# Attended columns turned on VectorE in blocks of 32 and projected inside the loop; slot numbers of the one-hots read from PSUM

### Which function is being tuned?

```python
# ffn: per group g of 4, pick 128 query rows and 64 key rows by a router, attend among them, scatter back
q_top, q_idx = jax.lax.top_k(q_logits, NQ)      # NQ = 128
queries = x[bidx, q_idx]
kv_top, kv_idx = jax.lax.top_k(kv_logits, NK)   # NK = 64
key_values = x[bidx, kv_idx]
...
# attn: 16 heads of 8, T = 1024, C = 128
scores = jnp.einsum('bhtd,bhsd->bhts', q, k) / jnp.sqrt(jnp.float32(D))
scores = jnp.where(causal[None, None], -jnp.inf, scores)
att = jax.nn.softmax(scores, axis=-1)
y = jnp.einsum('bhts,bhsd->bhtd', att, v)
y = y.transpose(0, 2, 1, 3).reshape(B, T, C)
return y @ W_proj.T
```

### Which lines change?

Attention: a finished unit is turned by VectorE straight from PSUM in 32x32 blocks (queries to partitions within each block), divided, and, once all four head groups of a 512-query chunk are in, turned back in 32x32 blocks into YT; the transposes on TensorE and ScalarE's copies of YT are gone. Chunks 0, 1 and 2 are projected and added to X inside the loop, three steps after the unit at which their bank is free; only chunk 3 is left for the end. Routed attention: 1..128 is put in PSUM bank 6 by a matmul with the identity, VectorE compares from there, and it makes the key columns of tiles 4, 9 and 14 too, so that GpSimd and ScalarE make 13 instead of 16.

```diff
@@ -115,11 +115,13 @@
+KEYS_DVE = (4, 9, 14)
+KEYS_ACT = [t for t in range(NT) if t not in KEYS_DVE]
...
@@ -271,15 +273,15 @@
-        v = carve(head + [("P", 3 * HG * HALF), ("yT", 2 * HALF), ("Y", NT * D), ("tmp", 2 * P),
+        v = carve(head + [("P", 3 * HG * HALF), ("yq", 2 * HALF), ("yn", QC * HALF), ("YT", B * T), ("tmp", 2 * P),
-        yT = v["yT"].rearrange("p (i q) -> p i q", i=2)
-        Y = v["Y"].rearrange("p (t d) -> p t d", t=NT)
-        YT = v["P"][:, 0:B * T]
+        yq = v["yq"].rearrange("p (i q) -> p i q", i=2)
+        yn = v["yn"].rearrange("p (i q) -> p i q", i=QC)
+        YT = v["YT"]
-        rc = v["rc"].rearrange("p (i t h) -> p i t h", i=2, t=4)
+        rc = v["rc"].rearrange("p (i n) -> p i n", i=2)
...
@@ -355,6 +357,12 @@
         ENDS = [n + 1 for n, x in enumerate(STEPS) if x[4]]
         UNIT = [sum(x[4] for x in STEPS[:n]) for n in range(len(STEPS) + 1)]
 
+        UNITS = B * NHG * QC
+        ADD_AT = [QC * NHG - 2, QC * NHG, UNITS - 2, UNITS - 1]
+        PROJECT_AFTER = [min(ENDS[u] + 3, len(STEPS) - 1) for u in ADD_AT[:-1]]
+        AP_BANK = [6 + u % 2 for u in ADD_AT]
+        assert ENDS[ADD_AT[0]] < ENDS[ADD_AT[0] + 1] and UNIT[-1] == UNITS
+
         stacked = lambda b, hg: "stack_1" if b else f"stack_0{hg}"
 
         block = ctx.enter_context(nc.Block())
@@ -494,11 +502,11 @@
                     nc.gpsimd.tensor_copy(T_[:, :, b, :, NK:KEYS],
                                           nullqk[:, :].rearrange("p (g h o) -> p g h o", g=G, o=1)).then_inc(sem("nullk", i), 1)
                 pool.wait_ge(*at("posTs", i, 1))
-                for t in range(NT):
-                    if t >= 8:
-                        pool.wait_ge(*at("Sk", i, t - 7))
+                for n, t in enumerate(KEYS_ACT):
+                    if n >= 8:
+                        pool.wait_ge(*at("Sk", i, n - 7))
                     j, r = spot(t)
-                    nc.gpsimd.tensor_tensor(KD[:, t % 8], iota1[:, 0:NK].unsqueeze(1).broadcast_to([P, G, NK]),
+                    nc.gpsimd.tensor_tensor(KD[:, n % 8], iota1[:, 0:NK].unsqueeze(1).broadcast_to([P, G, NK]),
                                             posT[:, j, r + G:r + 2 * G].unsqueeze(2).broadcast_to([P, G, NK]),
                                             ALU.subtract).then_inc(sem("kdiff", i), 1)
                 pool.wait_ge(sem("null_in"), 48)
@@ -779,9 +787,14 @@
                     dve.wait_ge(sem("folds"), 2 * G + 2)
                 for t in range(NT):
                     j, r = spot(t)
+                    if t in KEYS_DVE:
+                        nc.vector.tensor_tensor(
+                            S[:, t // TB, t % TB, G * NQ:].rearrange("p (g s) -> p g s", g=G),
+                            ps[:, 6, 0:NK].unsqueeze(1).broadcast_to([P, G, NK]),
+                            posT[:, j, r + G:r + 2 * G].unsqueeze(2).broadcast_to([P, G, NK]), ALU.is_equal)
                     nc.vector.tensor_tensor(
                         S[:, t // TB, t % TB, 0:G * NQ].rearrange("p (g s) -> p g s", g=G),
-                        iota1.unsqueeze(1).broadcast_to([P, G, NQ]),
+                        ps[:, 6, 0:P].unsqueeze(1).broadcast_to([P, G, NQ]),
                         posT[:, j, r:r + G].unsqueeze(2).broadcast_to([P, G, NQ]), ALU.is_equal
                         ).then_inc(sem("S", i), 1)
 
@@ -1195,28 +1208,31 @@
                     dve.wait_ge(*at("scr", i, 16 * 4 * len(SAME) * B))
                     for b in range(B):
                         row_maxima(b)
-                for u in range(UNIT[-1]):
-                    b, hg, qc = u // (NHG * QC), u // QC % NHG, u % QC
-                    dve.wait_ge(*at("pvs", i, ENDS[u]))
-                    if u >= 2:
-                        dve.wait_ge(*at("yTt", i, u - 1))
-                    nc.vector.tensor_copy(yT[:, u % 2, :], ps[:, 6 + u % 2, :]).then_inc(sem("yT", i), 1)
-                    dve.wait_ge(*at("yTt", i, u + 1))
-                    src = ps[:, 6 + u % 2, :].rearrange("p (t h c) -> p t h c", t=4, h=HG)
-                    link(nc.vector.reciprocal(rc[:, u % 2], src[:, :, :, AD]))
-                    t0 = TB * b + 4 * qc
-                    nc.vector.tensor_tensor(
-                        Y[:, t0:t0 + 4, HG * AD * hg:HG * AD * (hg + 1)].rearrange("p t (h d) -> p t h d", h=HG),
-                        src[:, :, :, 0:AD], rc[:, u % 2].unsqueeze(3).broadcast_to([P, 4, HG, AD]), ALU.mult
-                        ).then_inc(sem("Y", i), 1)
-                for c in range(NC):
+                def add_projected(c):
                     dve.wait_ge(*at("aproj", i, c + 1))
                     xs = X[:, 4 * c:4 * c + 4, :]
-                    nc.vector.tensor_tensor(xs, xs, ps[:, 4 + c, :].rearrange("p (t d) -> p t d", t=4), ALU.add
+                    nc.vector.tensor_tensor(xs, xs, ps[:, AP_BANK[c], :].rearrange("p (t d) -> p t d", t=4), ALU.add
                                             ).then_inc(sem("x_chunk"), 1)
                     dve.wait_ge(*x_of(i + 1, c))
                     if i < last:
                         row_stats(c, i + 1)
+
+                for u in range(UNIT[-1]):
+                    b, hg, qc = u // (NHG * QC), u // QC % NHG, u % QC
+                    dve.wait_ge(*at("pvs", i, ENDS[u]))
+                    nc.vector.transpose(yq[:, u % 2, :], ps[:, 6 + u % 2, :]).then_inc(sem("yq", i), 1)
+                    dve.wait_ge(*at("yq", i, u + 1))
+                    src = yq[:, u % 2, :].rearrange("p (n c) -> p n c", c=32)
+                    link(nc.vector.reciprocal(rc[:, u % 2], src[:, :, AD]))
+                    ins = nc.vector.tensor_tensor(
+                        yn[:, qc, :].rearrange("p (n c) -> p n c", c=32)[:, :, AD * hg:AD * (hg + 1)],
+                        src[:, :, 0:AD], rc[:, u % 2].unsqueeze(2).broadcast_to([P, HALF // 32, AD]), ALU.mult)
+                    if hg == NHG - 1:
+                        link(ins)
+                        c = QC * b + qc
+                        nc.vector.transpose(YT[:, HALF * c:HALF * (c + 1)], yn[:, qc, :]).then_inc(sem("YT", i), 1)
+                    if u in ADD_AT:
+                        add_projected(ADD_AT.index(u))
 
             nc.vector.memset(zeroone[:, 0, :], 0.0)
             nc.vector.memset(zeroone[:, 1, :], 1.0).then_inc(sem("once"), 1)
@@ -1313,18 +1329,19 @@
                                          ).then_inc(sem("folded"), 1)
                 preload(ACT.Exp)
 
-                def keys_one_hot(t):
-
-                    act.wait_ge(*at("kabs", i, t + 1))
-                    nc.scalar.activation(S[:, t // TB, t % TB, G * NQ:], KD[:, t % 8].rearrange("p g s -> p (g s)"),
+                def keys_one_hot(n):
+
+                    t = KEYS_ACT[n]
+                    act.wait_ge(*at("kabs", i, n + 1))
+                    nc.scalar.activation(S[:, t // TB, t % TB, G * NQ:], KD[:, n % 8].rearrange("p g s -> p (g s)"),
                                          ACT.Relu, scale=-1.0, bias=warm[:, 0:1]).then_inc(sem("Sk", i), 1)
 
-                for t in range(NT):
-                    act.wait_ge(*at("kdiff", i, t + 1))
-                    nc.scalar.activation(KD[:, t % 8], KD[:, t % 8], ACT.Abs).then_inc(sem("kabs", i), 1)
-                    if t:
-                        keys_one_hot(t - 1)
-                keys_one_hot(NT - 1)
+                for n in range(len(KEYS_ACT)):
+                    act.wait_ge(*at("kdiff", i, n + 1))
+                    nc.scalar.activation(KD[:, n % 8], KD[:, n % 8], ACT.Abs).then_inc(sem("kabs", i), 1)
+                    if n:
+                        keys_one_hot(n - 1)
+                keys_one_hot(len(KEYS_ACT) - 1)
                 for b in range(B):
                     act.wait_ge(*at("gather", i, b + 1))
                     nc.scalar.activation(XQ[:, b, :], ps[:, 2 * b, :], ACT.Copy)
@@ -1448,9 +1465,6 @@
                         src = ps[:, 2 * (k % 3):2 * (k % 3) + 2, 0:n * len(us)].rearrange("p r (u n) -> p r u n", u=len(us))
                         dst = Pa[:, s_ % 3, 2 * us[0]:2 * us[-1] + 2, 0:n].rearrange("p (u r) n -> p r u n", r=2)
                         nc.scalar.activation(dst, src, ACT.Exp, scale=AD ** -0.5).then_inc(sem("exp", i), 1)
-                for c in range(NC):
-                    act.wait_ge(*at("YTp", i, c + 1))
-                    nc.scalar.activation(YT[:, HALF * c:HALF * (c + 1)], ps[:, c, :], ACT.Copy).then_inc(sem("YT", i), 1)
 
             def moe(i):
                 before = kinds[:i].count("moe")
@@ -1648,6 +1662,9 @@
                                      start=(e == 0), stop=(e == ET - 1))
                     ins.then_inc(sem("folds"), 1)
                     pe.wait_ge(sem("folded"), 2 * G)
+                if i == 0:
+                    pe.wait_ge(sem("centred"), 3)
+                mm(ps[:, 6, 0:P], ident, iota1, start=True, stop=True)
                 pe.wait_ge(*at("pos", i, 2))
                 pe.wait_ge(sem("once"), 2)
```

(40 more changed lines are left out.)

### Where does the old version spend its time?

The page is one execution under the profiler, slowest core; times in us unless marked ns, Lnnn a source line. Parts: engine busy times, 40 slices in busy tenths (PEclk is TensorE's granted clock), DMA queues, the critical chain, the costliest instruction groups (busy, mean ns, idle before and its releaser), DMA issues. The chain is left out here.

```text
span 811.8 us, 13446 instructions
## 1 busy us (share of the span) xinstructions
PE 641.5 (79%) x4710; PEld 468.1 (58%) x4710; DVE 459.0 (57%) x1401; ACT 441.7 (54%) x847; POOL 336.2 (41%) x422
## 2 busy tenths in 40 slices
PE   6879777479999998049877599999729758999990
PEld 3757574222222224036567589999628747999980
DVE  7894859931111115985747545556556783555572
ACT  5565534579999995536544444444424373444440
POOL 1173343203332221256150657765431046677553
PEclk9689999569999999559998789999959967999996
DMA  8220000668000000002000576667330028666654
GB/s 327 95 73 35 1 2 0 207 213 305 6 2 1 2 1 1 1 4 104 1 1 8 148 252 217 214 190 203 110 103 1 1 63 291 209 217 194 192 162 161
DMA packets 36470, 87.60 MB, mean 108 GB/s; under 512 B 5169, under 2 KB 20145, under 8 KB 35377
## 3 DMA queue, kind: packets, MB, share of 16 engines
q1 hardware_dynamic: 31280, 76.13, 28.5%
q0 software_dynamic: 5120, 10.58, 4.6%
HBM read 69.75 MB, written 16.94 MB: 107 GB/s over the span
## 5 line engine op out<-in xcount | busy, mean ns | idle before, releaser
L1959 PE MATMUL ps<-arena 128*128 128x256 f32 (+1 forms) x768 | 156.8, 356 | 2.3 <-issue 1.2
L1505 ACT ACTIVATE arena<-ps,arena 128x256 f32<-128x256 f32 (+1 forms) x192 | 84.1, 438 | 129.1 <-issue 76.5
L1959 PEld LDWEIGHTS ps<-arena 128*128 128x128 f32 x768 | 129.9, 196 | 19.0 <-issue 3.4
L1450 ACT ACTIVATE arena<-ps 128x1024 f32<-128x1024 f32 (+2 forms) x160 | 135.8, 957 | 4.0 <-PE ps L1854 2.6
L975 DVE SCALAR_TENSOR_TENSOR arena<-ps,arena 128x256 f32<-128x256 f32 (+1 forms) x192 | 84.3, 440 | 82.3 <-ACT arena L1505 80.4
L611 POOL DMA_INDIRECT yd<-arena,wqk x80 | 78.6, 983 | 68.5 <-DVE arena L997 57.5
L575 POOL DMA_INDIRECT arena<-xs,wqk x80 | 77.6, 970 | 31.4 <-issue 15.2
L563 POOL TENSOR_SCALAR_AFFINE_SELECT arena<-arena 128x512 f32<-128x512 f32 x64 | 40.6, 635 | 111.8 <-ACT arena L1450 111.8
L1871 PE MATMUL ps<-arena 128*32 128x512 f32 (+3 forms) x768 | 83.3, 506 | 2.7 <-DVE arena L1208 1.6
L1970 PE MATMUL ps<-arena 128*128 128x128 f32 x640 | 79.5, 275 | 2.0 <-DVE arena L997 2.0
L1970 PEld LDWEIGHTS ps<-arena 128*128 128x128 f32 x640 | 75.2, 192 | 2.5 <-issue 2.4
(11 more groups left out here) (297 smaller groups left out, 1184.6 us busy)
## 6 DMA issues: line engine op xcount, KB each, us to landing
arena<-in_wall SPq DMA_DIRECT2D x48, 836.0 KB, 4.6
arena<-slots SPq DMA_DIRECT2D x2, 2048.0 KB, 7.2
arena<-scr_q SPq DMA_DIRECT2D x8, 512.0 KB, 6.6
arena<-scr_k SPq DMA_DIRECT2D x8, 512.0 KB, 7.7
arena<-yd SPq DMA_DIRECT2D x8, 512.0 KB, 5.5
xs<-Xn SPq DMA_DIRECT2D x8, 260.0 KB, 5.2
scr_q<-arena SPq DMA_DIRECT2D x4, 384.0 KB, 4.4
scr_k<-arena SPq DMA_DIRECT2D x4, 384.0 KB, 4.0
```

The costliest lines, as they stand in the source:

```text
L1450: nc.scalar.activation(dst, src, ACT.Exp, scale=AD ** -0.5).then_inc(sem("exp", i), 1)
L1505: nc.scalar.activation(sl[:, k % 3, 0:rows], ps[:, k % 3, 0:rows], ACT.Silu, bias=raw[:, slot, EW_BA + f:EW_BA + f + 1]).then_inc(sem("sil ...
L1959: ins = mm(ps[:, bank, 0:rows], raw[:, slot, w + P * f:w + P * (f + 1)], xTt[:, j % 2, 0:rows], start=True, stop=True)
```

### What were the times without the change?

| what | before |
|---|---|
| median of three runs | 814.76 us |
| the profiled execution: its own time, its span | 813.59 us, 811.8 us |
| busy share of the span: TensorE, VectorE, ScalarE, GpSimd | 79%, 57%, 54%, 41% |
| softmax loop, 176 to 310 us: exps of ScalarE, idle before them | 130.6 us, 2.5 us |
| first exit from attention: last unit's copy starts, last chunk's statistics end | 310.76 us, 323.0 us |
| gather of the second routed attention: first one-hot starts, last gather matmul starts | 354.41 us, 373.2 us |
| gather of the first routed attention: first one-hot starts, first copy of the first half's result | 44.64 us, 62.26 us |
| ScalarE on one tile of key columns (absolute value, relu) | 0.42 us, 0.49 us |
| gather matmuls of one tile, from start to start, when nothing is waited for | 0.70 us |
| the same, first tiles of the second gather, at a lower granted clock | 1.28 us |

### Faster or slower?

New time over old: 0.9832, so faster.

| | before | after |
|---|---|---|
| median | 814.49 us (4 runs, 813.77 to 816.13) | 801.04 us (4 runs, 799.70 to 802.47) |
| ratio, with its 95% interval | | 0.9832 (0.9809 to 0.9856) |
| the profiled execution: its own time, its span | 813.59 us, 811.8 us | 801.41 us, 799.5 us |
| busy: TensorE, VectorE, ScalarE, GpSimd | 641.5, 459.0, 441.7, 336.2 us | 626.7, 448.7, 430.7, 319.2 us |

A forecast was written before the change was run, and what follows sets the result against it. ScalarE's exps were taken to pace the softmax loop, TensorE's queue the exit and TensorE the gathers' end. Gains of 1.0 + 5.4 + 7.6 = 14.0 us gave 800.8 us, between 796.5 and 806.5 us.

The forecast's parts named there:

- 1.0 us in the softmax loop: Softmax loop: taking 64 transposes off TensorE and putting 12 projections in gives back 1 us; VectorE's longer work is hidden.
- 5.4 us at the exit from attention: Exit from attention: with only chunk 3 left, the router logits end near 319.3 instead of 324.7.
- 7.6 us in the two gathers: Both gathers: TensorE ends about 3.6 us earlier in the second and 4 us in the first, 7.6 us together.
- the price of ScalarE's key tiles: Gathers: ScalarE's 13 tiles of key columns at 0.91 us take 11.8 us.
- the bound on what the loop can give back: Softmax loop: ScalarE's exps set the pace with 2.5 us idle, so little more than part of that can be gained.
- four tiles slow at first: Gathers: TensorE takes 0.70 us a tile, with four tiles slow at first.
- The price of a compare: Gathers: 0.69 us from an add with one PSUM operand; 16 compares and three key compares take 12.2 us instead of 16.0.
- the last unit held back by chunk 2's statistics: Exit: the last add starts near 314.2, perhaps delayed 0.4 us by chunk 2's statistics.
- The 5.2 us: Exit: the next sub-layer's transposes and router logits, behind the last projection in TensorE's queue, take some 5.2 us together.
- The forecast's way to a slower kernel: Compares from PSUM still take 1.0 us, projections delay exps over 4 us, exit gives under 2 us: about 819 us; slower 0.02.

### Why the prediction came out right, and where it did not

The forecast was 800.8 us, between 796.5 and 806.5 us, from 1.0 us in the softmax loop, 5.4 us at the exit from attention and 7.6 us in the two gathers. Measured were 801.04 us, from 814.49 us. Two steps behind it failed, the price of ScalarE's key tiles and the bound on what the loop can give back; in the loop and at the exit the sizes came out by misses that cancel.

**The main cause** is in two halves. In the two gathers (from the first one-hot to the first matmul on the gathered rows) VectorE's compares, which make the one-hots of the queries, and GpSimd's subtractions, the first step for the keys, no longer hold each other up: a compare fell from 1097 to 681 ns and a subtraction from 1057 to 612 ns, and the gathers from 20.1 us each to 16.2 and 17.1 us. With the compares reading SBUF again both were back at 1096 and 1057 ns, and the gathers took 18.2 us each; with the same compares reading SBUF but waiting until GpSimd was done, they took 681 and 616 ns. In attention, from the first exp to VectorE's first use of the next router logits, 155.2 us became 148.9 us, because finished units are turned on VectorE and not by TensorE and ScalarE: with all projections moved back behind the loop the same stretch was still 148.8 us, in a second trace 149.5 us.

**The gathers, 7.6 us forecast, 6.9 us in the traces.** That TensorE would end up setting the pace at 0.70 us a tile, four tiles slow at first in the second gather, came true. The first gather gave 3.9 us (4.0 forecast). The second gave 3.0 us (3.6 forecast), and its slow tiles are not the reason: they took 5.3 us, near the forecast's four at 1.28 us, and from the first gather matmul to the start of the last it was 13.6 us, against 13.5 us for four tiles at 1.28 and twelve at 0.70 us. What is left lies ahead of the first gather matmul. It started 2.2 us behind the first one-hot, when ScalarE's first key columns were in, and the forecast gave no figure for that. The price of a compare, 0.69 us taken from an add with one operand in PSUM, was near the measured 0.68 us, but with starts 0.62 us apart VectorE's 19 compares took 10.7 us and not 12.2. The forecast tied this price to the PSUM operand alone, did not say why a compare had needed 1.0 us before, and did not have GpSimd's subtractions getting faster. The source is not the reason: an SBUF compare undisturbed takes the same. The Trainium skill (SBUF — State Buffer, "Who interferes with whom") says that a VectorE instruction with two SBUF inputs contends with a GpSimd instruction that reads SBUF, and that one with at most one SBUF input, outside the 2-port modes, does not. The runs agree, with 1096 against 681 ns.

**The split of the key columns.** This step failed. The forecast counted on ScalarE's 13 tiles at 0.91 us in 11.8 us, so that 13 tiles instead of 16 mattered. ScalarE did a tile every 0.71 us: the 0.91 us added two instructions' lengths, where their starts are closer. With all 16 tiles of key columns on GpSimd and ScalarE the gathers took 14.8 and 16.2 us, with the split, in another run at a like clock, 14.8 and 16.3 us. The three key compares on VectorE bring nothing once the PSUM operand is there; without it they saved 1.8 us a gather (18.2 us, against 20.1 us before).

**The loop, 1.0 us forecast, 1.0 us measured, for a reason that was wrong.** The step that failed was "the loop can give back little more than part of that idle time", 2.5 us. With no projection inside, the loop took 134.4 us (135.1 us in a second trace) instead of 138.2 us: turning on VectorE is worth 3.9 us (3.2 us). Part of it was never shown as idle time: the same 160 exps covered 135.8 us before and 133.7 us there, as the records of consecutive exps overlap more, and the widest of them start 0.903 instead of 0.914 us apart at the median. The runs do not separate what gave this, the transposes off TensorE or the PSUM bank that comes free at once with the turn: before, TensorE waited seven times for VectorE's division to free it, 1.6 us in total, and after not at all. The three projections in the loop then cost 2.9 us of this (2.1 us in a second pair of traces; three further traces with the projections inside have a loop of 136.5 to 136.8 us), as ScalarE waits for TensorE five times for 4.7 us instead of twice for 2.2 us. The forecast had the balance and neither of its two sides, which is luck.

**The exit, 5.4 us forecast, 5.3 us measured, and half of it paid elsewhere.** The exit runs from the last exp to VectorE's first use of the logits. Read rightly were the one chunk left and the last unit held back by chunk 2's statistics (0.9 us, 0.4 us forecast). But the last add came 6.1 us behind the last exp, where the forecast has 5.2 to 5.6 us, and transposes and logits took 4.1 us behind the last projection, where it has 5.2 us: two misses that cancel. The 5.2 us was too long mostly because of the clock. The forecast read the last logits as 18 small matmuls in about 1.9 us; the row has 10 in 1.82 us (12 in 1.93 us in the whole trace), at a granted clock of 0.50. In the kernel after, the clock was 1.00 there and 12 took 1.38 us; in the trace with the compares reading SBUF it was 0.50 for part of that way, and transposes and logits took 5.4 us. Nor did the logits end the exit: VectorE last waited for ScalarE's square root for the row statistics, queued behind the copy of chunk 3's transposes.

The 5.3 us hangs on that clock. In three traces of kernels with the same attention code the granted clock fell to 0.50 behind the last projection, the first twelve transposes took 2.3 to 2.8 us instead of 1.5, and the exit was 12.9 us instead of 11.7. To credit the whole gain to the change's early projections was wrong, too. With all four adds behind the loop the exit was 14.5 us, already 2.5 us shorter than the 17.0 us before, mostly because from the start of the last unit's copy or turn to the first add it is 2.0 us instead of 4.1 us. The other 2.8 us, which the early projections do save there, they cost in the loop, or most of it (2.9 and 2.1 us).

**The other side.** The forecast's way to a slower kernel had two conditions. Compares that still take 1.0 us with a PSUM operand did not come: all 32 took between 680 and 692 ns. Projections that hold up the exps by more than 4 us were closer to the truth: it was 2.1 to 2.9 us.

### What carries over to other kernels?

When two engines show the same odd length side by side, here 1.10 and 1.06 us for 512 and 256 elements, look for one of their instructions that ran alone: the shortest compare of the kernel before took 691 ns. If VectorE then has two SBUF operands while GpSimd reads SBUF, put one of them into PSUM: here a compare went from 1.10 to 0.68 us and a subtraction from 1.06 to 0.61 us.

On an engine that is busy almost throughout, "idle before" is not the most that can be won: here the exps had 2.5 us of it, and the loop without its projections became 3.9 us shorter. Compare the distance between starts with and without a late partner, and price work that moves into the loop in the same way, not at zero because other engines are idle there.

A total alone can mislead by its spread. The kernels with three projections inside the loop and with all four behind it seemed 2.9 us apart when measured on different occasions and, on one chip, were 1.3 us apart the other way. The stretch in which they differ had spoken against the 2.9 us before, with 148.9 against 148.8 us.

### What did the runs show that was not expected?

Stretches with the same instructions differ between executions. The first one-hot starts between 43.3 and 48.7 us; in the kernel with 48.7 us TensorE had a granted clock of 0.75 up to there, in the one with 43.3 us 0.88. The gathers of identical code took 14.8, 16.2, 16.2 and 17.4 us for the first and 16.3 to 17.1 us for the second. The first twelve transposes behind the last projection of attention, in the kernel after and in the one whose compares read SBUF again, took:

```profile
309.12 1.47 PE L1572 MATMUL ps<-consts,X 128*128 128x128 f32 x12
...
310.74 2.73 PE L1572 MATMUL ps<-consts,X 128*128 128x128 f32 x12
```

In the second the granted clock was 0.50 from 310.8 to 313.4 us, in the first it was 1.00. In linear attention, which the change does not touch, the first projections ran at a granted clock of 0.65 before and 0.50 after, here in three stretches of the kernel after:

```profile
590.00:594.50 4.50, 1.54 (x12) 0.95 (x10) 1.26 (x5) 4.47 (x11) 1.90 (x1) 0.86 0.00 0
594.50:599.00 4.50, 4.50 (x13) 3.67 (x14) 0.00 (x0) 1.12 (x3) 2.60 (x1) 0.50 0.00 0
599.00:605.20 6.20, 6.20 (x29) 5.07 (x29) 4.59 (x5) 5.02 (x10) 0.00 (x0) 0.91 0.01 3
```

From the first key projection (594.5 us) to the first query projection (605.4 us) it took 10.9 us, and 9.6 us before. This is 1.3 us of the 1.7 us that the last line of the table of stretches lost. What decides in which execution the clock falls at such a place stays open.

Side by side, a compare and a subtraction took 1.0 us together, less than the 1.2 us of the two undisturbed (0.62 and 0.58 us from start to start), so they did not exclude each other for their whole length.
